# Turning the core's own normalised tokens: transposing transfers in place of TensorE transposes

## What was changed

The own tokens are no longer transposed by TensorE. ScalarE and VectorE split the normalised tile where it lies, token-major in SBUF, into a high and a low part (`xn_parts`, in the memory of `u_sb`, which is written later). SyncE then issues a transposing transfer for each part of each tile, eight in all, into `xto`, ahead of the loads of gate0 and up0. The four splits stand together on each engine. On TensorE `vp` tile 3 moves ahead of the first prefix state, and the product `ko` 0 ahead of the third; it waits for all eight transfers.

```diff
-        o_sb, u_sb = sb("o_sb", [2, D]), sb("u_sb", [NT, D])
+        o_sb, u_region = sb("o_sb", [2, D]), sb("u_region", [NT * D])
+        u_sb = u_region[:].rearrange("p (n f) -> p n f", n=NT)
+        xn_parts = parts(u_region, 0, [NT, D])
...
# SyncE
-            for piece in ("q", "u", "o", "gate0", "up0"):
+            for piece in ("q", "u", "o"):
                 load(piece)
+
+            def turn(t, s):
+                sp.wait_ge(*((xo_low, t + 1) if s else (x_hi, NT + t + 1)))
+                sp.dma_start_transpose(xto[s][:, :, tile(t)], xn_parts[s][:, t, :]).then_inc(xo_turned, 16)
+
+            for t0 in (0, 2):
+                for s in range(2):
+                    turn(t0, s)
+                    turn(t0 + 1, s)
+            load("gate0")
+            load("up0")
...
# TensorE
             two_tiles("vp", "v")
-            normed_transposes("xo", xb, 0, xn_ready, 5)
-            normed_transposes("xo", xb, 1, xn_ready, 6)
             token_major("vp", xtp, 2, "v")
             norms("q")
             norms("u")
-            normed_transposes("xo", xb, 2, xn_ready, 7)
-            normed_transposes("xo", xb, 3, xn_ready, 8)
+            token_major("vp", xtp, 3, "v")
             prefix_state(0)
-            token_major("vp", xtp, 3, "v")
             prefix_state(1)
+            te.wait_ge(xo_turned, 16 * 2 * NT)
+            feature_major("ko", "k", xto, 0)
             prefix_state(2)
-            te.wait_ge(freed["xo"], NT)
-            feature_major("ko", "k", xto, 0)
             prefix_state(3)
...
# ScalarE
+            def xo_high(t):
+                act.wait_ge(xn_ready, NT + t + 1)
+                copy(xn_parts[0][:, t, :], xb[:, t, :], scale=X_UP).then_inc(x_hi, 1)
...
             square("u")
-            x_high("xo", xto, 0, x_hi, X_UP, bank_of["xo", 0])
-            x_high("xo", xto, 1, x_hi, X_UP, bank_of["xo", 1])
+            for t in range(NT):
+                xo_high(t)
             v_high("vp", v_pre, 0, 0)
             v_high("vp", v_pre, 1, 1)
             v_high("vp", v_pre, 2, 2)
             kd_high(2)
-            x_high("xo", xto, 2, x_hi, X_UP, bank_of["xo", 2])
-            x_high("xo", xto, 3, x_hi, X_UP, bank_of["xo", 3])
             kd_high(3)
...
-            act.wait_ge(pe["xo"], NT)
-
+            act.wait_ge(xo_low, NT)
...
# VectorE
+            def xo_split(t):
+                dve.wait_ge(x_hi, NT + t + 1)
+                stt(xn_parts[1][:, t, :], xb[:, t, :], X_UP, xn_parts[0][:, t, :], ALU.mult, ALU.subtract).then_inc(xo_low, 1)
...
             in_turn(layer_norm(xb, xb, 0, NT, xn_ready, True))
-            x_low("xo", xto, 0, x_hi, 4, X_UP, bank_of["xo", 0])
-            x_low("xo", xto, 1, x_hi, 5, X_UP, bank_of["xo", 1])
+            for t in range(NT):
+                xo_split(t)
...
             v_low("vp", v_pre, 2, 2)
-            x_low("xo", xto, 2, x_hi, 6, X_UP, bank_of["xo", 2])
-            x_low("xo", xto, 3, x_hi, 7, X_UP, bank_of["xo", 3])
             low("q")
```

More of the change, by code:

```diff
@@ L250, in build_program @@
         block_mask = cst[:, C_BLOCK:C_BLOCK + P]
-        KINDS = ("xp", "kp", "vp", "xo", "stp", "ko", "qo", "vo", "kt", "sc", "o", "st", "u", "gt", "wo",
+        KINDS = ("xp", "kp", "vp", "stp", "ko", "qo", "vo", "kt", "sc", "o", "st", "u", "gt", "wo",
                  "x2", "gu", "dn", "fl", "nm")
@@ L267, in build_program @@
         stored = sem("stored")
+        xo_low, xo_turned = sem("xo_low"), sem("xo_turned")
         ones_ready, tables_ready, mask_done = sem("ones_ready"), sem("tables_ready"), sem("mask_done")
```

## The program it belongs to

```python
x = x + attn(_layernorm(x), slope_rate, W_qkvu, W_out)
x = x + ffn(_layernorm(x), gate_w, up_w, down_w, gate_s, up_s, down_s)

# attn: 16 heads of 32, blocks along the sequence
q, k, v, u = split(x @ W_qkvu.T)        # q = silu(q), k = silu(k)
out = (q * q_decay) @ kv + ((q @ k.T) * diag_decay) @ v
kv  = block_decay * kv + (k * k_decay).T @ v
o   = o * rsqrt(mean(o * o) + 1e-6)
attn = (u * o) @ W_out.T
# ffn
h = silu((x @ gate_w.T) * gate_s) * (x @ up_w.T)*up_s
ffn = (h @ down_w.T) * down_s
```

## Where the time went without the edit

| | before |
|---|---|
| time, median of 3 runs | 191.26 us (190.55 to 192.0) |
| profiled execution: its own time | 189.68 us |
| profiled execution: span of the slowest core | 187.9 us (cores 185.6 to 187.9) |
| PE busy | 175.0 us, 93% |
| DVE busy | 140.6 us, 75% |
| ACT busy | 129.0 us, 69% |
| POOL busy | 56.4 us, 30% |
| chain that ended last | PE 67%, DVE 13%, ACT 7%, DMA 4% |

### Profiler output for the unedited kernel

The page is one execution under the profiler, slowest core; times in us unless marked ns, Lnnn a source line. Parts: engine busy times, 40 slices in busy tenths (PEclk is TensorE's granted clock), DMA queues, the critical chain, the costliest instruction groups (busy, mean ns, idle before and its releaser), DMA issues.

```text
span 187.9 us, 3889 instructions; the slowest of 8 cores (185.6 to 187.9 us)
## 1 busy us (share of the span) xinstructions
PE 175.0 (93%) x1490; PEld 116.5 (62%) x1490; DVE 140.6 (75%) x309; ACT 129.0 (69%) x216; POOL 56.4 (30%) x78
## 2 busy tenths in 40 slices
PE   7978999999999999999999998999999999989950
PEld 7953544764444444567686555958889889554630
DVE  2669779959995537996999699979999689970170
ACT  3999699798799367495898687495994698520000
POOL 2024040799102522664437505020313000000070
PEclk9999999999998889999999999999999999999996
DMA  3999715102464200653112192056000000000032
GB/s 122 259 326 327 239 77 174 52 0 75 148 223 141 85 0 0 227 149 134 58 61 59 31 256 106 3 170 201 26 3 0 0 5 0 3 3 0 3 140 90
DMA packets 5127, 18.70 MB, mean 100 GB/s; under 512 B 624, under 2 KB 880, under 8 KB 3952
## 3 DMA queue, kind: packets, MB, share of 16 engines
q1 hardware_dynamic: 4960, 18.35, 30.4%
q10 hardware_dynamic: 144, 0.02, 0.1%
HBM read 17.32 MB, written 1.05 MB: 98 GB/s over the span
## 4 chain that ended last, share of the span: by engine, by line
PE 67%; DVE 13%; ACT 7%; DMA 4%; POOL 2%; issue 2%; SPq 1%; ACTq 0%; POOLq 0%
PE main L440 14%; PE main L573 11%; PE main L477 11%; PE sc_ps L573 9%; PE main L731 8%; DMA raw<-w_k 4%; DVE kvq_up L1106 3%; PE sc_ps L440 2%; PE sc_ps L731 2%; PE main L418 2%; ACT att_h L765 2%; ACT kvq_up L765 2%; DVE xb L1073 1%; PE main L545 1%; POOL tmp L1404 1%
## 5 line engine op out<-in xcount | busy, mean ns | idle before, releaser
L477 PE MATMUL main<-xto_region,kvq_up 128*128 128x512 f16 x84 | 20.1, 402 | 0.0
L731 PE MATMUL main<-stacks,att_h 128*128 128x512 f16 x66 | 14.7, 379 | 0.7 <-issue 0.7
L477 PEld LDWEIGHTS main<-xto_region,kvq_up 128*128 128x128 f16 x84 | 8.6, 104 | 10.5 <-issue 4.6
L573 PE MATMUL main<-pre_v,gate_region 128*128 128x256 f16 x96 | 14.4, 272 | 0.7 <-DVE h L1359 0.4
L1519 POOL TENSOR_TENSOR xa<-xa,u_sb 128x512 f32<-128x512 f32 x3 | 3.8, 1267 | 35.4 <-DVE u_sb L1387 35.3
L573 PE MATMUL main<-pre_v,kvq_up 128*128 128x256 f16 x96 | 14.4, 273 | 0.0
L1106 DVE SCALAR_TENSOR_TENSOR kvq_up<-raw,w_scale,kvq_up 128x2048 f16<-128x2048 f32 (+2 forms) x7 | 12.0, 1726 | 3.1 <-ACT kvq_up L765 3.1
L1404 POOL TENSOR_TENSOR tmp<-kd_region,tmp 128x512 f16<-128x512 f32 x7 | 9.4, 1353 | 13.6 <-DVE xb L1073 7.7
L573 PE MATMUL sc_ps<-pre_v,kvq_up 128*128 128x256 f16 x80 | 12.0, 273 | 0.0
L440 PE MATMUL main<-kvq_up,xto_region 128*128 128x512 f16 x48 | 12.0, 404 | 0.0
L573 PE MATMUL sc_ps<-pre_v,gate_region 128*128 128x256 f16 x80 | 12.0, 272 | 0.0
(11 more groups left out here) (227 smaller groups left out, 436.6 us busy)
## 6 DMA issues: line engine op xcount, KB each, us to landing
raw<-w_gate SPq DMA_DIRECT2D x2, 1024.0 KB, 5.8
raw<-w_up SPq DMA_DIRECT2D x2, 1024.0 KB, 6.2
xa<-x_pre SPq DMA_DIRECT2D x2, 512.0 KB, 7.0
raw<-w_v SPq DMA_DIRECT2D x2, 512.0 KB, 10.3
xb<-x_own SPq DMA_DIRECT2D x1, 1024.0 KB, 13.1
raw<-w_q SPq DMA_DIRECT2D x1, 1024.0 KB, 15.8
raw<-w_u SPq DMA_DIRECT2D x1, 1024.0 KB, 7.1
raw<-w_o SPq DMA_DIRECT2D x1, 1024.0 KB, 6.9
```

What stands on the lines that cost most here:

```text
L477: last = nc.tensor.matmul(ps[:], weight(m, s, c)[:, g * P:(g + 1) * P], a[w][:, c, :], start=(c == 0 and n == 0), stop=(c == DC - 1 and n ...
L573: last = nc.tensor.matmul(ps[:, i * HALF:(i + 1) * HALF], weight(m, w, c)[:, cc * P:(cc + 1) * P], x2t[part][:, cc, tok], start=(part == 0 ...
L731: last = nc.tensor.matmul(ps[:, a:b], h_t[s][:, c, tile(t)], weight("down", w, c)[:, a:b], start=(c == 0 and n == 0), stop=(c == FC - 1 an ...
```

## Forecast, written ahead of the run

The prediction took TensorE to bound the stretch: 2.2 us of transposes leave it, but turned parts landing at about 43 start the product about 2 us behind break-even, so 191.3 + 1.9 is about 193.2 us, range 189.3 to 198.0.

## Measured

Slower: a run takes 2.4% more time than it did.

The changed kernel took 196.51 us (median of 10 runs), the kernel before it 191.98 us in the 10 runs beside it: a ratio of 1.024, 95% interval 1.021 to 1.027, that is 4.5 us. In some executions the cores of one die run at a lower granted clock and end later (one of the ten took 208.93 us); the ratios leave these out. The profiled executions are 189.68 us before (span 187.9) and 195.96 us after (span 194.2). That of the kernel before was faster than any of its ten timed runs (190.55 to 194.0 us), so the two profiles lie further apart than the medians do.

What follows compares the result with a forecast made beforehand.

Steps and rivals of the forecast that it cites:

- That TensorE bounds the stretch and the rest, so that a wait there reaches the end: TensorE idles only 0.33 us between 32.0 and 41.7 us and is nearly full afterwards, so most of a delay reaches the end.
- That 2.2 us of transposes leave TensorE: On TensorE, 16 transposes go: the next product starts at 32.0 instead of 33.27, what follows 0.9 us sooner again.
- That the eight transfers take one and a half times a plain load of 1 MB, 8.7 us and waits, and land at 43: On SyncE's queue, transfers begin near 33.5 and take 1.5 times the plain 5.8 us, plus waits, landing at about 43.
- Break-even: At TensorE's first own-token product: the new order neither gains nor loses if the turned parts have landed by about 41.0.
- That a wait costs its own length: TensorE idles from 38.9 to 43 and the product starts about 2 us behind break-even; 1.9 us is added in all.
- That the splits keep their size: The splits, now reading SBUF, keep their number and roughly their size; two low splits took 1.29 us, four end near 36.2.
- That the load of gate0 behind the transfers costs nothing: The gate0 load, queued behind the transfers, waits for its buffer anyway: no cost unless issuing lasts past 44.

## Looking back

### Why the prediction had the direction and not the size

**The main cause.** The kernel is 2.4% (4.5 us) slower because the own tokens are ready too late for TensorE. SyncE needs about 1.25 us to issue one transposing transfer (medians of the cores 1.24 to 1.27 us for 512 columns, 1.22 to 1.25 for 256), and one of the eight took 2.0 to 2.8 us; all eight and the landing of the last took 13.2 us on the slowest core. TensorE idled 6.39 us for them on the slowest core (5.6 to 6.4 on the eight), and its clock fell to half meanwhile. Two kernels that differ only in the kind of these eight transfers, with the order of the other engines mended in both, took 188.7 us (plain, the tokens then not turned; 0.995 of before) and 194.3 us (transposing; 1.025 of before).

**That TensorE bounds the stretch and the rest, so that a wait there reaches the end.** Right in the main. In the profiles the stretch around the change grew from 13.5 to 20.1 us in the median of the cores, what follows it changed by 0.7 us, and the spans' median grew by 6.6 us. Between the two kernels that differ only in the kind of transfer the stretch differs by 5.25 us and the time by 5.6. But the medians of the timed runs before and after the change lie only 4.5 us apart. The profiled execution of the kernel before was 2.3 us faster than its median, and where the timed runs spend those 2 us isn't shown.

**That 2.2 us of transposes leave TensorE.** Right: 2.17 us by the starts, and they closed up as forecast, but for 0.78 us in which TensorE waited for GpSimd.

**That the eight transfers take one and a half times a plain load of 1 MB, 8.7 us and waits, and land at 43.** This is the step that failed. It priced them by bytes, from a plain 1,024 KB load that lands in 5.8 us. They landed at 47.2, after 13.2 us, so the first product of the own tokens started 14.4 us after the start of the stretch. Break-even, the start at which the new order would neither win nor lose, was 9.0 us after it; the forecast put the product 2 us behind that, hence 1.9 us slower in all, and it came 5.4 us behind. It was the number of transfers that set this and not the bytes: with each cut into two of half the width, the same 1 MB took 16 issues of 1.25 us, SyncE was busy for 21.8 us and the kernel took 205.1 us. Plain transfers of the same parts took SyncE 5.0 us for eight. The prediction named the eight issues on one queue as something no row prices; that was where the time lay. The Trainium skill, page "VectorE: DVE Perf Modes", section "The three transpose paths", has 1309 ns for the transpose of one 128 x 128 block of bfloat16 by DMA. No run here times a single block. The figure near it in the traces is of something else: 1.27 us was the issue of one instruction with four such blocks of float16, and 1.25 us with two, so the page's figure times the number of blocks would have been far too long here.

**That a wait costs its own length.** This is a second term, which the forecast put at nothing: its sum had the idle time alone. The first product behind it ran at 1.2 GHz and took 4.59 us for 2.75: 1.84 us more, on a clock that had fallen at 44 us, with TensorE idle since 40.8. With spare matmuls in the wait the clock stayed at 1.0 and the product took 2.76 us. That kernel was slower in total all the same (1.034 of before); TensorE then idled 1.4 to 3.5 us much later on seven of eight cores, for nothing that the profile names; so these 1.84 us are shown for the stretch and not for the total.

**That the splits keep their size.** For the splits themselves right (2.49 us for four on VectorE). But their operand moved from PSUM to SBUF, and that the sum left out. While VectorE ran them, GpSimd's subtraction took 3.34 us on all eight cores, where it had taken 1.16. With plain transfers it took 3.34 us as well, and 1.16 again once the splits read their second operand from PSUM (and compared instead of subtracting, at the same length). The Trainium skill states the rule on the page "SBUF — State Buffer", section "SBUF: two separate sides": a VectorE instruction with two SBUF inputs and a GpSimd one that reads SBUF share one pair of ports, and the one that starts first has it alone for its whole length. This trace agrees: VectorE's first split began at 34.55, GpSimd's subtraction at 34.71, and it ended at 38.06, 1.0 us after the last split. The copies of the decayed keys on ScalarE wait for GpSimd, and everything behind them in ScalarE's fixed order was late by about 2 us: with GpSimd free, ScalarE ended its sum of squares of the o weights 2.0 us sooner on the slowest core, counted from the start of the stretch.

**A second cause behind the first.** That delay costs 0.78 us in the changed kernel, for the rest it is covered by the wait for the transfers. Without the transposing it comes to light: with plain transfers alone the kernel took 1.012 of before, with the fourth value tile's split also moved ahead 1.011, and only when, on top of both, GpSimd was freed (0.997) or ScalarE's gaps were filled with its later work (0.995) was the loss gone. The mended order by itself brought nothing as long as the transfers transposed (1.025).

**That the load of gate0 behind the transfers costs nothing.** Right, though its condition failed: issuing lasted past 44, to 45.9. But gate0's buffer came free only at 47.15, when VectorE ended the low part of q's weights, and the load was issued at 47.17.

What stays open: with plain transfers and ScalarE's gaps filled the stretch is still 15.0 us against 13.5, yet the time is 0.5% under that of before. The trace of the kernel before is from the first session only, so where the 1.5 us are regained isn't shown.

### What to carry to other kernels

Price a string of transposing transfers by their number, not their bytes: here about 1.27 us of the issuing engine's time each, about 1.5 us more for one of them, and 2.5 us from the start of the last issue to its landing. They pay only where the first reader is further off than that; here TensorE was ready 6.8 us after the first issue, and they took 13.2 (slowest core). And when a second operand of VectorE moves from PSUM to SBUF, look at what GpSimd does in that moment; a fixed order on another engine can carry its delay to TensorE, where it shows only after the larger wait is gone.

### What the runs showed of the hardware

- A transposing transfer from SBUF to SBUF took SyncE 1.22 to 1.25 us for 128 x 256 and 1.24 to 1.27 us for 128 x 512 (medians of the cores); on nearly every core one in the string took 1.8 to 3.0 us. A plain load took 0.33 us to issue, and a plain transfer from SBUF to SBUF in a string of eight 0.48 to 0.61 us.
- While four VectorE instructions with two SBUF operands ran in a row (34.55 to 37.04 us), a GpSimd subtraction begun at 34.71 got almost nothing done: it ended at 38.06, 1.0 us after the last of them, where alone it takes 1.16 us. So it hardly got in between two of them.
- TensorE idled from 40.8 to 47.2 us and was busy from then on; its granted clock went to 0.50 (1.2 GHz) at 44 and was back at 1.0 (2.4 GHz) at 51.
- In the first session both kernels had a later stretch at 0.81 with TensorE fully busy, before the change too, in its profile (stretch, then busy us of PE, PEld, DVE, ACT, POOL, granted clock, DMA share, GB/s):

```profile
60.00:65.00 5.00, 5.00 (x22) 2.33 (x21) 2.81 (x10) 2.18 (x4) 1.74 (x3) 0.81 0.41 161
```

In the later sessions no core shows this stretch at 0.81, and from the second own key product to the end it was 139.05 us (the median of the kernel with ScalarE's gaps filled) against 140.64 (before, first session); so only ratios are compared across sessions.
